# The closing sum of eight expert rows per token shared by TensorE and VectorE, and the last part of w_down loaded ahead of the tile loads

**Trace summary.** One profiled execution on the slowest core, in us unless ns is written; L12 is line 12 of the kernel. 1 busy time (PEld: TensorE's weight loads), 2 busy tenths in 40 slices (PEclk: granted clock), 3 DMA queues, 4 the chain that ended last, 5 costly groups with the idle time before them and its releaser, 6 DMA issues.

```text
span 817.8 us, 14598 instructions
## 1 busy us (share of the span) xinstructions
PE 637.1 (78%) x3867; PEld 496.9 (61%) x3868; DVE 505.9 (62%) x1578; ACT 389.5 (48%) x1451; POOL 422.6 (52%) x451
## 2 busy tenths in 40 slices
PE   4899898889889888988514899999999999993000
PEld 4477666566566656665303788888888788883000
DVE  0667787777777777777571444445444545453996
ACT  1466656556565655656301455555555455551000
POOL 1222555556655555665563466667665766664221
PEclk9999999999999999999955999999999999997555
DMA  9998322222122222212466455555555555333981
GB/s 281 239 224 172 112 77 84 77 97 90 58 97 80 81 84 90 90 64 86 130 195 171 117 158 153 148 160 164 152 153 143 161 160 162 107 79 124 425 337 38
DMA packets 67381, 114.89 MB, mean 140 GB/s; under 512 B 13699, under 2 KB 53083, under 8 KB 64992
## 3 DMA queue, kind: packets, MB, share of 16 engines
q1 hardware_dynamic: 52000, 80.90, 35.0%
q0 software_dynamic: 15360, 33.74, 11.1%
HBM read 70.20 MB, written 52.76 MB: 150 GB/s over the span
## 4 chain that ended last, share of the span: by engine, by line
PE 33%; issue 7%; DVE 4%; DMA 3%; POOL 2%; DVEq 1%; SPq 0%; POOLq 0%; ACT 0%
PE pS L1039 7%; PE pE L1039 7%; PE pY L1056 5%; PE pM L1056 5%; PE pT L1031 3%; DVE scratch L869 3%; PE pQ L1031 2%; POOL rows L459 2%; PE pZ L1046 1%; PE pR L1046 1%; DMA wdn<-in_w_down 1%; DVEq L59 1%; DMA parts<-scratch,idt 1%; DMA wgu<-parts 1%; SPq L404 0%
## 5 line engine op out<-in xcount | busy, mean ns | idle before, releaser
L512 POOL DMA_INDIRECT parts<-scratch,idt x192 | 188.1, 979 | 120.9 <-issue 75.9
L459 POOL DMA_INDIRECT rows<-wdn,slots x120 | 118.0, 984 | 41.9 <-issue 32.8
L850 DVE TENSOR_SCALAR idt<-xt,skip 128x1 int32<-128x1 f32 x192 | 41.0, 213 | 154.5 <-ACT act_ L607 154.5
L480 POOL TENSOR_TENSOR wdn<-wdn 128x256 f32<-128x256 f32 x64 | 47.0, 734 | 138.2 <-DVE wdn L703 137.6
L579 ACT ACTIVATE wdn<-pS,wdn 128x128 f32<-128x128 f32 x256 | 90.3, 374 | 0.0
L1039 PE MATMUL pE<-wgu,xtT 128*128 x384 | 80.1, 332 | 0.0
L1039 PE MATMUL pS<-wgu,xtT 128*128 x384 | 79.6, 330 | 0.0
L933 PEld LDWEIGHTS pS<-wdn 128*128 128x128 f32 x512 | 68.0, 193 | 14.6 <-issue 10.9
L918 PE MATMUL pQ<-wdn 96*128 96x512 f32 x128 | 73.7, 658 | 0.4 <-ACT wdn L572 0.4
L933 PE MATMUL pS<-wdn 128*128 128x128 f32 x512 | 68.0, 276 | 0.0
L987 PE MATMUL pY<-wdn 128*128 128x256 f32 x256 | 66.8, 383 | 0.3 <-ACT wdn L550 0.3
(11 more groups left out here) (181 smaller groups left out, 1413.6 us busy)
## 6 DMA issues: line engine op xcount, KB each, us to landing
xt<-rows SPq DMA_DIRECT2D x192, 129.0 KB, 2.2
wgu<-in_w_gu SPq DMA_DIRECT2D x16, 768.0 KB, 3.9
wgu<-parts SPq DMA_DIRECT2D x12, 1024.0 KB, 18.5
rows<-xt SPq DMA_DIRECT2D x8, 1032.0 KB, 10.1
wdn<-parts SPq DMA_DIRECT2D x4, 1024.0 KB, 27.7
parts<-scratch,idt POOLq DMA_INDIRECT x192, 3.0
wdn<-in_ctx SPq DMA_DIRECT2D x16, 128.0 KB, 2.0
wgu<-in_w_o SPq DMA_DIRECT2D x1, 2048.0 KB, 10.2
```

Source lines behind the costliest of these rows:

```text
L459: nc.gpsimd.indirect_dma_start(rows.ap(), bass.IndirectOffsetOnAxis(ap=slots[:, a, k:k + 1], axis=0), outrow[a][:, k, :], None).then_inc(S ...
L480: nc.gpsimd.tensor_tensor(qs[:, gg % 2, :, LAT:P], ropet[:, 0], ropet[:, 1], ALU.add).then_inc(S["rope_set"][gg], 1)
L512: nc.gpsimd.indirect_dma_start(parts.ap(), bass.IndirectOffsetOnAxis(ap=idt[:, t % XB:t % XB + 1], axis=0), yt[:, p, :], None, bounds_chec ...
```

**Starting point.**

| what | us |
|---|---|
| median of three runs | 818.11 |
| the three runs | 816.19 to 818.16 |
| profiled execution, its own time | 819.94 |
| span of its trace | 817.8 |

**Computes.**

```python
x = x + xattn(layernorm(x), ctx, seg)          # x: 16 blocks of 128 tokens, 256 columns, f32
h = layernorm(x)                               # 2048 tokens
probs = softmax(h @ W_router)                  # 64 experts
top_w, top_idx = top_k(probs, 8)
top_w = top_w / sum(top_w)
# for each token, over its eight experts e:
out = sum_e (top_w[e] * silu(h @ W_gate[e]) * (h @ W_up[e])) @ W_down[e]
x = x + out                                    # W_gate, W_up: 256 x 96, W_down: 96 x 256 each
```

**Modification.** In the closing part, blocks with an even number are summed by TensorE: eight matmuls with the identity gather the eight rows in PSUM. Blocks with an odd number are summed by VectorE in three halvings, each one addition of two contiguous halves in place. VectorE then adds either result to `xall`; GpSimd has no part in it any more. The load of the last part of w_down is issued before the tile loads, as soon as the sends of blocks 0 to 14 have landed; the sends of block 15 count on a semaphore of their own, `sent_end`.

```diff
@@ SyncE
             sp.wait_ge(S["tab_all"], 1)
 
+            sp.wait_ge(S["sent"], (NB - 1) * TOPK * 16)
+            load_down(DOWN_LAST, NE)
+
             def load_tiles(n):
                 first = entries(sp, 1, n * UNROLL, UNROLL, SPARE)
                 if isinstance(n, int):
-                    sp.wait_ge(S["sent"], NB * TOPK * 16)
+                    sp.wait_ge(S["sent_end"], TOPK * 16)
                 for t in range(UNROLL):
 
                     if not early_tile(n, t - XB):
                         sp.wait_ge(S["hid_set"][(t - XB) % NCH], tile_done(n, t - XB))
                     sp.dma_start(xt[:, t % XB, :], rows.ap()[bass.ds(first[t], P), :]).then_inc(xt_ld[t % XB], 16)
-                    if isinstance(n, int) and t == XB - 1:
-                        load_down(DOWN_LAST, NE)
@@ GpSimd
-                                                 outrow[a][:, k, :], None).then_inc(S["sent"], 16)
+                                                 outrow[a][:, k, :], None).then_inc(S["sent_end" if a else "sent"], 16)
@@
-            for h in range(NB):
-                pool.wait_ge(S["red_set"], h + 1)
-                nc.gpsimd.tensor_tensor(xall[:, h, :], xall[:, h, :], yt[:, h % NCH, :], ALU.add).then_inc(S["fin_set"], 1)
@@ VectorE
+            halvings = [0]
+
+            def halve(h, width):
+
+                halvings[0] += 1
+                V.tensor_tensor(gathered[h][:, 0:width], gathered[h][:, 0:width], gathered[h][:, width:2 * width], ALU.add
+                                ).then_inc(S["red_set"], 1)
+                dve.wait_ge(S["red_set"], halvings[0])
+
             for h in range(NB):
-                dve.wait_ge(part_ld[h][0], part_ld[h][1] + 16)
-                if h >= NCH:
-                    dve.wait_ge(S["fin_set"], h - NCH + 1)
-                V.tensor_reduce(yt[:, h % NCH, :], gathered[h].rearrange("p (k d) -> p d k", k=TOPK), AX.X, ALU.add
-                                ).then_inc(S["red_set"], 1)
+                if h % 2 == 0:
+                    dve.wait_ge(S["sum_mm"], h // 2 + 1)
+                    part = (pY, pM)[h // 2 % 2][:, 0:D]
+                else:
+                    dve.wait_ge(part_ld[h][0], part_ld[h][1] + 16)
+                    halve(h, 4 * D)
+                    halve(h, 2 * D)
+                    halve(h, D)
+                    part = gathered[h][:, 0:D]
+                V.tensor_tensor(xall[:, h, :], xall[:, h, :], part, ALU.add).then_inc(S["fin_set"], 1)
@@ TensorE
             slots_of(pe, slot)
+
+            for h in range(0, NB, 2):
+                pe.wait_ge(part_ld[h][0], part_ld[h][1] + 16)
+                if h >= 4:
+                    pe.wait_ge(S["fin_set"], h - 3)
+                for k in range(TOPK):
+                    last = T.matmul((pY, pM)[h // 2 % 2][:, 0:D], ident, gathered[h][:, k * D:(k + 1) * D],
+                                    start=(k == 0), stop=(k == TOPK - 1))
+                last.then_inc(S["sum_mm"], 1)
```

More of the change, by code:

```diff
@@ L221, in build @@
                   "prob_set sel_set eq_set picked_set w8_set psum_set pinv_set rank_mm place_set placem_set slot8_set slots_set "
-                  "before_set xcopy_set srow_set sent "
+                  "before_set xcopy_set srow_set sent sent_end "
                   "map_mm map_s tab_diag tab_ev tab_all "
-                  "passed_pool passed_dve stored red_set fin_set").split():
+                  "passed_pool passed_dve stored red_set sum_mm fin_set").split():
             s_(n)
```

**Outcome.** Run time went down by 2.4%.

The change takes the median from 817.42 us (four runs of the kernel before) to 798.44 us (796.81 to 800.33, four runs): a ratio of 0.9764, 95% interval 0.9742 to 0.9786, or 19.0 us less. The profiled execution took 796.81 us, span 794.7 us.

A forecast was written before the change was run, and what follows sets the result against it. The prediction took the loads to bound the closing stretch after the change. It summed 13 us at the end and 3.4 to 4.4 us at the tile loop's start to about 17 us, forecasting 801 us, range 795 to 809.

The forecast's parts named there:

- The loads bound the end: Closing sum: loads take 4.95 us a pair of blocks, TensorE 3.4 and VectorE about 3.4; last addition near 797, not 810.8.
- The five terms that were listed for VectorE: Closing sum, VectorE's work per pair of blocks: 1.35, 0.70, 0.42, 0.42 and 0.42 us, put at about 3.4 us.
- TensorE at the full clock: Closing sum: TensorE's eight matmuls for a block take 0.43 us each at the full clock, 3.4 us in all.
- The danger named in the forecast: Closing sum: TensorE stays at clock 0.50, eight blocks last 55 us, total about 821 us; chance of slower 0.02.
- 3.4 to 4.4 us from the early load of w_down: Tile loop's start: gain from issuing w_down's last part some ten microseconds earlier, 3.4 us plus perhaps 1 us for the clock.
- I take 3.4 us out of the path: Tile loop's start: the first down matmul's 3.4 us idle behind the w_down transfer goes entirely.
- beside the last row sends: Before the tile loop: where the w_down load would be issued, some ten microseconds earlier with the same bytes.
- The further 1 us for the clock: Tile loop's start: perhaps 1 us more gained because TensorE need not start again at a lower clock.
- A tail of about 7 us that stays: After the last addition: a store and the program's end stay about 7 us; stores queued behind loads may add 1 us.

**Why the prediction was right in the sum and wrong in two of its terms.**

**The measured outcome and its main cause.** The kernel became 19.0 us faster, 817.42 to 798.44 us; 801 us, 795 to 809, had been forecast. The main cause is that the closing sum no longer runs at the pace of VectorE's strided reduction, 3.52 us a block, but at that of the loads, 2.48 us a block. In the traces the stretch from the end of the tile loop to the last addition fell from 66.0 to 51.9 us, 14.1 us less; with the new closing sum alone it was 52.4 us, and with the old closing sum and only w_down loaded early 66.1 us. Another 4.5 us are the end of the program: GpSimd makes no closing addition any more, and its DRAIN, the instruction that ends its program, is hidden. Together 18.6 of the 19.0 us.

**The loads bound the end: right.** The forecast had loads of 4.95 us a pair of blocks, 3.4 us on TensorE and 3.4 us on VectorE. The trace shows 4.96 to 4.98 us a pair, 3.72 us on TensorE and 3.2 us on VectorE (758.06 to 761.25 us), with TensorE waiting 1.24 to 1.27 us for each load in the middle of the stretch. (The five terms that were listed for VectorE add up to 3.3 us, and the first halving, put at 1.35 us as twice 0.70, which is 1.40, took 1.22; nothing hung on either.) Loading half the bytes of 12 blocks, with all sums still made, shortened the stretch by another 10.4 us. Neither the sharing nor the halvings is the cause by itself: VectorE alone with halvings took 53.4 us for the stretch (there VectorE, at 2.78 us a block, was the bound), TensorE and VectorE with the old strided reduction 53.5 us.

The loads ran at 416 to 428 GB/s from 748 to 784 us, as 16 transfers of 1 MiB issued by SyncE. The DMA page of the Trainium skill ("DMA: Bandwidth & Descriptors", section "Bandwidth") has 425 GB/s for a transfer of 16 MB from HBM to SBUF that GpSimd issues, with the pair's other core idle; the windows here agree with it. The last addition was forecast 13.8 us earlier (797 for 810.8) for the closing sum, and 14.1 us was measured. The forecast had some 4 us from the landing of the last block to the last addition. At 2.48 us a block from the thirteenth block's sum at 780.06 us on, the last block lands at about 787.5 us (an estimate from these rows), 4.7 us ahead of 792.15: VectorE takes the last even block, whose sum TensorE finishes at 788.9 us, before it halves the last odd one.

**TensorE at the full clock: right for most of it.** The danger named in the forecast was that TensorE, granted 0.50 of its clock (the lower of its two levels; 1.00 is the upper) when the sums begin, stays there, so that the eight sums last 55 us. It was granted 0.50 for most of its first block (5.55 us) and 1.00 for the next five (3.6 to 3.7 us each). After a wait of 2.44 us for the thirteenth block's load it fell to a mean of 0.57 over 780 to 784 us, and that sum took 5.39 us; three other traces with the shared sum and all loads show the same, 5.38 to 5.41 us after waits of 2.46 to 2.77 us. That cost little: the load of the next even block came, at 2.48 us a block, at about 785.0 us (an estimate), and its sum started at 785.3. Why the thirteenth block's load let TensorE start 6.2 us after the start before it, and not 5.0, was not found out.

**3.4 to 4.4 us from the early load of w_down: wrong.** The step that failed was "I take 3.4 us out of the path". The wait did go, but with the early load alone the kernel took 821.96 us against 822.29, a ratio of 0.9995 (0.9976 to 1.0015): at most 2 us are won. (The two traces of before and after differ by 4.1 us between the last row send and the end of the tile loop, but they are the slowest and the fastest of their runs, and another trace with the load in its old place is 2.0 us shorter there than the first.) Two things were overlooked. The wait is not 3.4 us in every run: with the load in its old place another trace showed 1.83 us. And the load now shares the DMA engines with the last row sends, which the tile loads wait for; they land 4.7 to 5.1 us after their last issue with the early load, and 2.6 to 2.7 us without it. Over the 4 us around that issue (436.2 to 440.2 us) the DMA engines were busy for 0.95 of the time in the trace of the whole change and 0.28 in the trace before. The forecast spoke of "beside the last row sends" and gave that no price. "DMA: Bandwidth & Descriptors" of the Trainium skill says, in "Queues, rings and completion order", that each DMA engine takes packets in turn from the queues it has work for; the later landing agrees with that, though no run here shows the packets' order. A wait of 1.8 to 3.4 us less 2.2 us of later landing leaves between 0.4 us lost and 1.2 us won (an estimate), which agrees with the measured time; no run takes the later landing away by itself. The further 1 us for the clock can't be told apart: before, the granted clock was 0.50 from the first tile's matmuls at 442.7 us to about 449.8 us, and again for some 3.4 us behind the wait; with the early load alone it was 0.50 in one stretch, from 449.2 to 457.0 us.

**A tail of about 7 us that stays: wrong, in the other direction.** The step was "a store and the end of the program, stays about 7 us". The tail fell to 2.5 us. Before, 4.6 us of it were SyncE's wait for GpSimd's DRAIN, not the store, which lands 2.1 us after its issue. One GpSimd instruction of 0.11 us put behind the last addition brought the tail back to 7.15 us and the ratio from 0.9764 to 0.9823. The chain of waits before ended in a closing piece of GpSimd, and the forecast did not read it as a part of the tail that the change removes. The two wrong terms, some 3 to 4 us too much at the start and 4.5 us missing at the end, nearly cancelled. That is luck: the forecast of the time was better than its reasons.

**What to carry to other kernels.**

When an engine reads what a stream of loads brings, compare its time for a block with the arrival interval of a block: here 3.52 us against 2.48 us. Either of two remedies alone brought 12.5 of the 14 us, one by bringing VectorE's time to 2.78 us, near the interval, the other by giving TensorE every second block, so that both engines stayed under the 4.96 us in which a pair arrives. Then look at the last blocks, where no load hides the sums any more. A transfer moved out of one wait lands in another stretch; price what shares the DMA engines there, above all if something waits for it. Look at which engine ends the program, and what its closing instructions cost, before calling the tail fixed.

**What the runs showed of the hardware that was not expected.**

- GpSimd's closing DRAIN took 6.9 to 8.8 us in all eight traces and ended 6.8 us after the end of GpSimd's last instruction in each; SyncE's took 0.013 us and ScalarE's 0.3 us. It costs time only where GpSimd works to the end: 7.0 to 7.15 us from the last addition to the span's end in three traces, 2.5 to 2.6 us in the five others.
- TensorE kept the full clock through five blocks of 3.6 to 3.7 us of matmuls with waits of 0.95 to 1.27 us between most of them, and lost it after one wait of 2.44 us (2.46 to 2.77 us in three other traces). At the start of the tile loop, with the load of w_down in its old place, it also fell after a wait of 1.83 us: 1.00 over 452 to 453 us and 0.50 over 454 to 457 us.
- 864 KiB of weights loaded beside the last indirect row sends delayed their landing by about 2.2 us, from 2.65 to about 4.8 us.
